# When the last loads of a residual block may go out between its stores

## The chip, the cores and the metric

The kernel runs on the eight cores of one Trainium2 chip. Each core works on its own four images out of 32, and no core waits for another. The metric is the device time in microseconds of the slowest core. All rows of the profile are of the slowest core of one profiled execution.

## The reference

A bottleneck block on images of 56 x 56 pixels and 512 channels, float32:

```
h = relu(bn1(group_conv1x1(x, w1)))      # 512 -> 128 channels, 8 groups
h = channel_shuffle(h, 8)
h = bn3(bn2(depthwise3x3(h)))
out = relu(x + bn4(group_conv1x1(h, w2)))  # 128 -> 512 channels, 8 groups
```

The input `x` is needed twice, for the first convolution and for the sum at the end. Per core, 25.7 MB are read and 25.7 MB are written.

## The kernel before

The four images of a core are cut into 18 chunks of 14 rows or 7 rows (`CHUNKS`). Chunks 0, 1, 16 and 17 have 7 rows ("halves", 784 KB each), the other fourteen have 14 rows ("units", 1568 KB each). In memory each partition's part of a chunk lies together, so that a chunk is one transfer of 128 long rows.

A chunk keeps one place in the on-chip buffer `x_sb` from its load to its store: the last ReLU writes the result over the input, and the store sends it off from there. `x_sb` holds 14 units, which is chunks 0 to 14 (`RESIDENT` is 15). The three late chunks 15, 16 and 17 are put where early ones were: chunk 15 over chunks 0 and 1, chunks 16 and 17 over the halves of chunk 2 (`PLACE`, `displaced`). A late chunk can therefore be loaded only when the chunks below it have been stored.

The arithmetic of a chunk runs over all engines. TensorE makes the first convolution (L493), ScalarE its ReLU (L347), VectorE the nine taps of the depthwise convolution (L442) with the centre tap on ScalarE or VectorE (L357, L430), ScalarE puts `x` and the bias into PSUM (L367, "seed"), TensorE adds the second convolution (L505), and ScalarE writes the last ReLU back to `x_sb` (L373). The order on TensorE and ScalarE is the list `TURNS`; a first convolution runs three to six chunks ahead of its chunk's second one (`LEADS`).

All transfers go out from SyncE (SP), in one queue and in the order that the block `sync` writes out:

- loads 0 to 14, each from the fourth on when the load three before it has landed;
- stores 0 to 3; store 3 waits until store 0 has landed (`OUTSTANDING` is 3, `STORES_FIRST` is 4);
- loads 15, 16 and 17 (L280 and L281), each when the stores of the chunks that it displaces have landed (L257 and L258);
- stores 4 to 17. Stores 4, 5 and 6 wait for loads 15, 16 and 17, one each (L274 and L275); from store 7 on a store waits until the store three before it has landed (L276 and L277). Every store also waits for the last ReLU of its chunk (L263).

A store goes out as one transfer; those of chunks 9 to 14 are cut in two (`store_parts`). A transfer adds 16 to its semaphore, one for each DMA engine that is done with its part; a wait for 16 ends when the slowest of them has landed. At the end SP waits for all stores (L283).

Of the kernel before, what the change touches and what calls it, by code (L numbers as in the profile page):

```python
# [40 lines left out]
N_CHUNKS, N_GROUPS = len(CHUNKS), len(GROUP_CHUNKS)  # L41
# [6 lines left out]
STORES_FIRST = 4  # L48
# [43 lines left out]
RESIDENT = next(c for c in range(1, N_CHUNKS) if PLACE[c] == 0)  # L92


def displaced(c):

    lo, hi = PLACE[c], PLACE[c] + KC * pixels(c)
    return [b for b in range(RESIDENT) if PLACE[b] < hi and lo < PLACE[b] + KC * pixels(b)] if c >= RESIDENT else []
# [52 lines left out]
def store_parts(c):  # L151

    return [(0, KC // 2), (KC // 2, KC)] if N_CHUNKS // 2 <= c < N_CHUNKS - 3 else [(0, KC)]


def build(nc, x, consts, out):
    ctx = ExitStack()
    with ctx:
# [3 lines left out]
        def sem(name):  # L162
            return ctx.enter_context(nc.semaphore(name))
# [24 lines left out]
        loaded = [sem(f"loaded{c}") for c in range(N_CHUNKS)]  # L188
        stored = [sem(f"stored{c}") for c in range(N_CHUNKS)]
# [23 lines left out]
        def dram(buf, c, lo=0, hi=KC):  # L213

            whole = buf[first_pixel(c) * C:(first_pixel(c) + pixels(c)) * C].rearrange("(p f) -> p f", p=P)
            return whole[:, lo * pixels(c):hi * pixels(c)]

        def on_chip(c, lo=0, hi=KC):
            return x_sb[:, PLACE[c] + lo * pixels(c):PLACE[c] + hi * pixels(c)]
# [34 lines left out]
        @block.sync  # L254
        def _(sp):
            def load(c):
                for b in displaced(c):  # L257
                    sp.wait_ge(stored[b], 16 * len(store_parts(b)))  # L258
                sp.dma_start(on_chip(c), dram(x, c)).then_inc(loaded[c], 16)  # L259

            def store(c):
                for lo, hi in store_parts(c):
                    sp.wait_ge(out_ready, c * KC + hi)  # L263
                    sp.dma_start(dram(out, c, lo, hi), on_chip(c, lo, hi)).then_inc(stored[c], 16)

            sp.dma_start(const_sb[:, :], consts).then_inc(consts_in, 16)  # L266
            for c in range(RESIDENT):
                if c >= OUTSTANDING:
                    sp.wait_ge(loaded[c - OUTSTANDING], 16)
                if c == RESIDENT - 1:  # L270
                    sp.wait_ge(w2_ready, 1)
                load(c)
            for c in range(N_CHUNKS):
                if STORES_FIRST <= c < STORES_FIRST + OUTSTANDING:  # L274
                    sp.wait_ge(loaded[RESIDENT + c - STORES_FIRST], 16)  # L275
                elif c >= OUTSTANDING:  # L276
                    sp.wait_ge(stored[c - OUTSTANDING], 16 * len(store_parts(c - OUTSTANDING)))  # L277
                store(c)
                if c == STORES_FIRST - 1:
                    for late in range(RESIDENT, N_CHUNKS):  # L280
                        load(late)  # L281
            for c in range(N_CHUNKS):
                sp.wait_ge(stored[c], 16 * len(store_parts(c)))  # L283
# [289 lines left out]
```

## Time and profile before

| | us |
|---|---|
| three runs | 161.58, 160.97, 161.55 |
| median | 161.55 |
| the profiled execution, its own time | 160.73 |
| its span, slowest core (core 2) | 159.0 |
| spans of the eight cores | 156.5 to 159.0 |

The span goes from the first to the last instruction of the core; the time of an execution is 1.7 us longer here. "PE" is TensorE's matmul unit, "PEld" its weight load, "DVE" VectorE, "ACT" ScalarE, "POOL" GpSimd, "SPq" the queue of SyncE. L259 is line 259 of the kernel. "Share" of DMA is the mean busy share of the core's sixteen DMA engines.

### The profile page before, as it was taken

What the parts mean: (1) busy time and instruction counts of PE and PEld (TensorE: products, weight loads), DVE (VectorE), ACT (ScalarE), POOL (GpSimd) and SP (SyncE); (2) the same over time, 40 slices, a digit from 0 to 9 for tenths busy, and PEclk for the clock granted to TensorE, in tenths of its full rate; (3) what the DMA queues carried; (4) which work ended last, traced back from release to release, by engine and by line L of the source; (5) the groups of instructions that cost most, each with busy time, mean ns of one, the idle gap of its engine ahead of it and who ended that gap; (6) DMA issues with size and microseconds to landing.
All of it is one profiled execution on the core that took longest, in us unless ns stands there. A gap on an engine that the chain in (4) does not pass through costs nothing.

```text
span 159.0 us, 1650 instructions; the slowest of 8 cores (156.5 to 159.0 us)
## 1 busy us (share of the span) xinstructions
PE 128.7 (81%) x528; PEld 55.4 (35%) x528; DVE 126.1 (79%) x136; ACT 126.6 (80%) x172; POOL 7.8 (5%) x30
## 2 busy tenths in 40 slices
PE   6261987899899795799999949999999999989100
PEld 2000432234344241454453525544443444433000
DVE  1419589999999999999999999999999999700000
ACT  3033299989999999199999994999999999999200
POOL 4382000000000000000000000000000000000000
PEclk9999999999999999599999996999999999999855
DMA  5899999999999999999999999999999999999981
GB/s 90 238 323 325 341 322 325 353 353 325 334 355 331 338 339 341 347 336 426 361 211 246 334 276 420 401 360 347 344 344 335 350 350 350 349 357 369 330 347 54
DMA packets 6199, 51.59 MB, mean 324 GB/s; under 512 B 688, under 2 KB 816, under 8 KB 3376
## 3 DMA queue, kind: packets, MB, share of 16 engines
q1 hardware_dynamic: 6192, 51.50, 96.0%
q8 instruction: 4, 0.07, 0.2%
q14 instruction: 3, 0.02, 0.1%
HBM read 25.81 MB, written 25.69 MB: 324 GB/s over the span
## 4 chain that ended last, share of the span: by engine, by line
DVE 38%; ACT 22%; issue 15%; DMA 9%; PE 8%; SPq 1%; DVEq 0%; ACTq 0%
DVE s_sb L442 36%; ACT ps L367 12%; DMA x_sb<-x 9%; ACT x_sb L373 8%; PE ps L505 6%; PE ps L493 2%; ACT r_sb L347 2%; DVE s_sb L430 1%; ACT s_sb L357 1%; SPq L259 1%; SPq L266 0%; DVEq L449 0%; ACTq L366 0%
## 5 line engine op out<-in xcount | busy, mean ns | idle before, releaser
L442 DVE SCALAR_TENSOR_TENSOR s_sb<-r_sb,const_sb,s_sb 128x770 f32<-128x770 f32 (+11 forms) x112 | 118.9, 1123 | 8.8 <-ACT s_sb L357 5.4
L505 PE MATMUL ps<-s_sb,w_sb 128*128 128x392 f32 x256 | 97.7, 524 | 9.0 <-DVE s_sb L442 4.7
L505 PEld LDWEIGHTS ps<-s_sb,w_sb 128*128 128x128 f32 x256 | 46.2, 195 | 61.0 <-ACT ps L367 20.7
L367 ACT ACTIVATE ps<-x_sb,work_sb 128x784 f32<-128x784 f32 (+1 forms) x72 | 65.7, 912 | 0.0
L373 ACT ACTIVATE x_sb<-ps 128x784 f32<-128x784 f32 (+1 forms) x72 | 57.0, 813 | 5.9 <-PE ps L505 5.9
L493 PE MATMUL ps<-x_sb,const_sb 128*32 128x392 f32 x256 | 27.4, 544 | 8.7 <-DMA x_sb<-x 8.7
L347 ACT ACTIVATE r_sb<-ps,work_sb 128x784 f32<-128x784 f32 (+1 forms) x18 | 17.4, 966 | 13.6 <-PE ps L493 13.6
L493 PEld LDWEIGHTS ps<-x_sb,const_sb 128*32 128x32 f32 x256 | 6.8, 114 | 26.4 <-issue 16.6
L357 ACT ACTIVATE s_sb<-r_sb,work_sb,const_sb 128x784 f32<-128x784 f32 (+2 forms) x7 | 8.0, 1139 | 0.2
L430 DVE TENSOR_SCALAR s_sb<-r_sb,const_sb,work_sb 128x784 f32<-128x784 f32 (+2 forms) x7 | 5.2, 742 | 0.0
L512 PE MATMUL ps<-s_sb 1*128 1x512 bf16 x8 | 3.6, 626 | 1.4 <-POOL s_sb L298 1.4
L403 DVE TENSOR_SCALAR sq_in<-const_sb 128x7 f32<-128x7 f32 x1 | 0.2, 171 | 3.0 <-DMA const_sb<-consts 3.0
L326 POOL TENSOR_SCALAR x_sb<-x_sb,work_sb 128x128 f32<-128x128 f32 x4 | 2.4, 618 | 0.1
L512 PEld LDWEIGHTS ps<-s_sb 1*128 1x128 bf16 x8 | 1.0, 135 | 3.0 <-issue 1.7
L483 PEld LDWEIGHTS ps<-x_sb 128*128 128x128 f32 x8 | 1.5, 283 | 1.3 <-issue 1.3
L334 ACT ACT_TABLE_LOAD x1 | 1.3, 1283 | 0.8 <-PEq L559 0.8
L483 PE MATMUL ps<-x_sb 128*128 128x128 f32 x8 | 1.7, 377 | 0.0
L323 POOL COPY x_sb<-const_sb 64x16 f32<-64x16 f32 x8 | 1.6, 194 | 0.5
L334 ACT ACTIVATE sq_out<-sq_in 128x7 f32<-128x7 f32 x1 | 0.2, 208 | 1.2 <-DVE sq_in L403 1.2
L338 ACT COPY w_sb<-ps 128x512 f32<-128x512 f32 x1 | 0.6, 575 | 0.0
L298 POOL MEMSET s_sb<- 1x512 bf16 x1 | 0.5, 514 | 0.3 <-POOLq L559 0.3
L329 POOL TENSOR_TENSOR work_sb<-work_sb,const_sb 128x4 f32<-128x4 f32 x1 | 0.5, 522 | 0.1
(28 smaller groups left out, 6.0 us busy)
## 6 DMA issues: line engine op xcount, KB each, us to landing
x_sb<-x SPq DMA_DIRECT2D x14, 1568.0 KB, 14.6
out<-x_sb SPq DMA_DIRECT2D x16, 784.0 KB, 12.2
out<-x_sb SPq DMA_DIRECT2D x8, 1568.0 KB, 13.5
x_sb<-x SPq DMA_DIRECT2D x4, 784.0 KB, 10.9
const_sb<-consts SPq DMA_DIRECT2D x1, 117.5 KB, 2.2
```

The costliest lines, as they stand in the source:

```text
L323: nc.gpsimd.tensor_copy(dst[:, :, at:at + 2], w2_dense[half, k]).then_inc(tables, 1)
L326: nc.gpsimd.tensor_scalar(diagonal[:, k], ident, scale4[:, k:k + 1], None, ALU.mult)\
L347: nc.scalar.activation(by_bank(r_rows(image, lo, hi)), pair(t), ACT.Relu, bias=bias1, scale=scale1).then_inc(r_ready, 1)
L357: nc.scalar.activation(s_of_group(g), r_rows(*group_rows(g)), ACT.Identity, bias=beta, scale=tap_column(0, 0)).then_inc(centred_act, 1)
L367: nc.scalar.activation(pair(t), by_bank(on_chip(c, k, k + 1)), ACT.Identity, bias=bias4[:, k:k + 1]).then_inc(seeded, 1)
L373: nc.scalar.activation(by_bank(on_chip(c, k, k + 1)), pair(t), ACT.Relu).then_inc(out_ready, 1)
L430: nc.vector.tensor_scalar(s_of_group(g), r_rows(*group_rows(g)), tap_column(0, 0), beta, ALU.mult, ALU.add).then_inc(centred_dve, 1)
L442: nc.vector.scalar_tensor_tensor(dst, rows(r_rows(image, lo + dr, hi + dr), dc), tap_column(dr, dc), dst, ALU.mult, ALU.add).then_inc(done, 1)
L483: last = nc.tensor.matmul(ps[:, 2 * (t % PAIRS), k * P:(k + 1) * P], w2_wide[:, k * P:(k + 1) * P], diagonal[:, k], start=(k == 0), stop=T ...
L493: last = nc.tensor.matmul(bank(t, h)[2 * MID * k:2 * MID * (k + 1)], w1_sb[:, k], x_sb[:, at:at + HALF], start=True, stop=True)
L505: last = nc.tensor.matmul(bank(t, h), w2_sb[:, k * P:(k + 1) * P], s_of(c, h * HALF, (h + 1) * HALF), start=False, stop=True, skip_group_c ...
L512: nc.tensor.matmul(ps[:, b], zeros[0:1, 0:P], zeros[:, :], start=True, stop=True).then_inc(banks_open, 1)
```

## The change

SP waits until store 3 has landed before it issues loads 15, 16 and 17; and stores 4, 5 and 6 each wait for load 17 (`N_CHUNKS - 1`) in place of loads 15, 16 and 17. Store 4 thus goes out when the last of the three loads has landed, and 5 and 6 follow without a further wait for a load. All other lines stay.

```diff
             for c in range(N_CHUNKS):
                 if STORES_FIRST <= c < STORES_FIRST + OUTSTANDING:
-                    sp.wait_ge(loaded[RESIDENT + c - STORES_FIRST], 16)
+                    sp.wait_ge(loaded[N_CHUNKS - 1], 16)
                 elif c >= OUTSTANDING:
                     sp.wait_ge(stored[c - OUTSTANDING], 16 * len(store_parts(c - OUTSTANDING)))
                 store(c)
                 if c == STORES_FIRST - 1:
+                    sp.wait_ge(stored[c], 16 * len(store_parts(c)))
                     for late in range(RESIDENT, N_CHUNKS):
                         load(late)
```

## Rows read from the trace of the kernel before

**Rows 1.** The page: busy time by engine, and the transfer queue.

```profile
PE 128.7 (81%) x528; PEld 55.4 (35%) x528; DVE 126.1 (79%) x136; ACT 126.6 (80%) x172; POOL 7.8 (5%) x30
...
q1 hardware_dynamic: 6192, 51.50, 96.0%
```

**Rows 2.** The chain that ended last, its last piece (start us, us, what).

```profile
147.81 0.50 ACT x_sb L373
```

**Rows 3.** Issues of SP (start us, us, line): constants, loads 0, 5, 14, store 3, ...

```profile
0.80 0.38 SPq L266 DMA_DIRECT2D const_sb<-consts  x1
1.23 0.89 SPq L259 DMA_DIRECT2D x_sb<-x  x2
...
15.92 0.33 SPq L259 DMA_DIRECT2D x_sb<-x  x1
...
60.35 0.33 SPq L259 DMA_DIRECT2D x_sb<-x  x1
...
75.21 0.33 SPq L264 DMA_DIRECT2D out<-x_sb  x1
77.67 0.34 SPq L259 DMA_DIRECT2D x_sb<-x  x1
...
94.05 0.34 SPq L264 DMA_DIRECT2D out<-x_sb  x1
...
99.12 0.33 SPq L264 DMA_DIRECT2D out<-x_sb  x1
...
150.42 0.33 SPq L264 DMA_DIRECT2D out<-x_sb  x1
```

**Rows 4.** Us to landing: constants, load 14, store 3, store 6, store 17.

```profile
const_sb<-consts SPq DMA_DIRECT2D x1, 117.5 KB, 2.2
...
x_sb<-x SPq DMA_DIRECT2D x1, 1568.0 KB, 12.9
...
out<-x_sb SPq DMA_DIRECT2D x1, 1568.0 KB, 14.2
...
out<-x_sb SPq DMA_DIRECT2D x1, 1568.0 KB, 13.5
...
out<-x_sb SPq DMA_DIRECT2D x1, 784.0 KB, 8.1
```

**Rows 5.** Waits of SP, whole run: us in total, times, longest.

```profile
SPq L264 <- DMA x_sb<-x: 12.9, 3, 8.6
SPq L263 <- ACT x_sb L373: 10.9, 4, 4.8
```

**Rows 6.** Stretches: busy us by engine; TensorE's clock, DMA share, GB/s end the line.

```profile
0.00:1.70 1.70, 0.34 (x1) 0.12 (x2) 0.00 (x0) 0.91 (x1) 1.10 (x7) 1.00 0.00 0
...
16.00:60.00 44.00, 39.62 (x216) 16.38 (x216) 41.47 (x41) 39.96 (x54) 0.00 (x0) 1.00 1.00 338
...
70.50:75.00 4.50, 4.50 (x26) 1.99 (x25) 4.50 (x4) 4.50 (x6) 0.00 (x0) 1.00 1.01 422
...
78.50:87.00 8.50, 8.50 (x50) 3.75 (x49) 8.36 (x6) 8.50 (x12) 0.00 (x0) 1.00 1.02 236
87.00:90.00 3.00, 3.00 (x10) 1.72 (x11) 3.00 (x3) 3.00 (x5) 0.00 (x0) 1.00 1.02 376
90.00:95.50 5.50, 3.43 (x10) 1.56 (x9) 5.50 (x4) 5.50 (x8) 0.00 (x0) 0.95 0.92 271
96.50:101.00 4.50, 4.50 (x12) 2.53 (x11) 4.39 (x4) 3.31 (x5) 0.00 (x0) 0.79 1.01 431
101.00:104.00 3.00, 3.00 (x10) 1.71 (x9) 3.00 (x3) 3.00 (x5) 0.00 (x0) 1.00 1.05 376
104.00:148.00 44.00, 43.09 (x138) 18.26 (x136) 33.75 (x44) 43.79 (x65) 0.00 (x0) 1.00 1.01 350
...
152.00:158.60 6.60, 0.00 (x0) 0.00 (x0) 0.00 (x0) 0.00 (x0) 0.00 (x0) 0.50 0.45 184
```

**Rows 7.** TensorE's instructions in order of time: the first convolution of chunk 15.

```profile
107.17 1.52 PE L493 MATMUL ps<-x_sb,const_sb 128*32 128x392 f32 x16
```

## The prediction

> **What bounds the kernel now.** I read four views, in this order: the page's busy shares, the issues of SP (the one engine that issues transfers) with their landings, a table of rates by stretch, and the waits.
>
> The busy shares first [rows 1]. PE, DVE and ACT are each near 80% of the span and the printed chain runs mostly through them, but the transfer queue fills 96.0% of sixteen DMA engines. Which one sets the end shows in the last stretch: the last arithmetic, a ReLU on ACT, starts at 147.81 us and takes 0.50 [rows 2], and the last store, issued at 150.42, lands 8.1 us later, at 158.5 [rows 3, 4]. From 148 us on only stores run. They are not late because arithmetic was late: the last store, issued 2 us after that ReLU, waited for the store three before it to land (the program's own limit of three in flight), not for data. So the end is that of the transfers, and any time in which the DMA engines stand idle or run slowly in mid-kernel comes out at the end, unless arithmetic is caught up with. Arithmetic is close behind: SP waits four times, 10.9 us in all, for ACT ahead of a store [rows 5]; but with other stores in flight the engines do not run dry then (share 1.01 from 104 to 148 us, [rows 6]).
>
> The issues and landings give the stretch that the change touches. Adding "us to landing" to an issue gives the time when the slowest of the sixteen engines is done [rows 3, 4]. Load 14 lands at 60.35 + 12.9 = 73.2; store 3 at 75.21 + 14.2 = 89.4; load 15, issued at 77.67, at 94.05, where store 4 that waits for it is issued; load 17 at 99.1, where store 6 is issued; store 6 itself at 99.12 + 13.5 = 112.6. One queue serves all of them in the order of issue, so I take the kernel as three legs of this slowest engine: stores 0 to 3 from 73.2 to 89.4 (16.2 us), loads 15 to 17 to 99.1 (9.7 us), stores 4 to 17 to 158.5 (59.4 us).
>
> The rates [rows 6] say what is wrong with the first leg. When loads give way to stores at 70.5 us, the rate is 422 GB/s for some 5 us; from 78.5 to 87.0 it is 236, although the DMA engines count as fully busy. Then it comes back. When loads give way to stores the second time, at 96.5, the rate is 431, then 376, then 350 for 44 us, with no such dip. The dip begins 0.8 us after load 15 was issued at 77.67, while stores 2 and 3 are still in the queue ahead of it. The same three units of data (a unit is a 14-row chunk, 1.61 MB; stores 0 to 3 are two halves and two units) take 112.6 - 99.1 = 13.5 us in stores 4 to 6, against 16.2 in stores 0 to 3.
>
> **The change part by part.** All of it is in SP's own queue; no engine's arithmetic, no transfer and no byte is added or taken away.
>
> *The wait for store 3 ahead of the late loads.* Today load 15 waits for stores 0 and 1, and loads 16 and 17 for store 2. Afterwards it waits until store 3 has landed. Load 15 is then not in the queue behind stores 2 and 3. If its presence makes the dip, the first leg takes 13.5 us as stores 4 to 6 do, and store 3 lands at 73.2 + 13.5 = 86.7, a gain of 2.7 us. If the dip is something else, the leg stays at 16.2 and the gain is nothing: these are the two ends. I take 86.7, since the second hand-over, equal in all but the late loads, has no dip.
>
> *The first standstill.* With nothing queued behind store 3, each DMA engine stops when its part is done, and restarts with load 15. What a restart costs shows only at the kernel's beginning: the constants are issued at 0.80, nothing moves before 1.7, and they have landed 2.2 us after the issue [rows 3, 4, 6]. So a restart costs from 1.0 us (first packet) to 2.2; I take 1.0, because the engines work again from the first packet on. The Trainium skill's page "DMA: Bandwidth & Descriptors" (section "Anatomy of one DMA", written of transfers that GpSimd issues) has a fixed cost near 2.0 us for each DMA, most of it the confirmation that the data landed; the 2.2 us of the constants look like it. By that rule two standstills would cost 4.0 us where I count 2.0, and the sum would be 2.0 us more; it speaks against the change.
>
> *The late loads from a standing start.* These are two units, 3.21 MB. The fast end is the streaming rate of 338 GB/s between 16 and 60 us [rows 6]: 9.5 us and 1.0 for the restart, 10.5. The slow end is the kernel's own beginning, where loads 0 to 2 are also two halves and one unit: first issue at 1.23, last landing at 15.92, where SP goes on with load 5 [rows 3], 14.7 us. Which of the two a restart in mid-kernel resembles no row shows: the empty queue resembles the beginning, the place in the kernel the stream. I take the middle, 12.6: the loads land at 86.7 + 12.6 = 99.3, against 99.1 today. Nobody misses them: load 15's first reader is the first convolution at 107.17 us [rows 7], a cover of 8 us.
>
> *The second standstill.* Store 4 today is issued at 94.05, when load 15 has landed, and its engines go on from load 17 with little idle time (share 0.92 from 90.0 to 95.5, [rows 6]). Afterwards it is issued at 99.3 and moves at 100.3. The price is 1.0 us (2.2 at the upper end), and the idle time of those engines that were done early. Behind that wait stand stores 5 and 6, whose own waits for loads 16 and 17 (part of 12.9 us in three waits, [rows 5]) then cost nothing; no arithmetic waits for a store, since chunks 4 to 14 keep their place to the end.
>
> *The last leg and its tail.* Stores 4 to 17 are 13 units, 20.87 MB. With all engines starting together I take the rates of the second hand-over [rows 6]: 4.5 us at 431 GB/s (1.94 MB), 3.0 at 376 (1.13 MB), the remaining 17.80 MB at 350 in 50.9 us: 58.4 us. To it comes the tail in which some engines are done and others not. Today it costs 6.6 us at 184 GB/s for 1.21 MB, which at 350 take 3.5: 3.1 us. A standstill lets the late engines catch up, so part of this tail moves to the middle and is not paid at the end. The bounds are 0 and 3.1; I take 1.0, nearer to the lower one because the spread then has only one leg in which to grow. 58.4 + 1.0 = 59.4, as today.
>
> The sum: 86.7 + 12.6 + 1.0 + 59.4 = 159.7 against 158.5, or 1.2 us later. The profiled execution took 160.73 us for a span of 159.0, so 161.9; the median of the three runs, 161.55, lies 0.8 above the profiled one, so I say **162.7**.
>
> **The rivals.**
> *The dip stays.* If stores 2 and 3 are slow for another reason than the loads behind them, the 2.7 us are not gained: 1.2 + 2.7 = 3.9 later, 165.5. For it: the dip sits in stores that were issued before load 15 and are served ahead of it. Against it: no dip after the second hand-over.
> *Faster: the loads run at full stream.* One mechanism, in the second leg: if the restart is at 338 GB/s at once, the leg takes 10.5 and not 12.6, and the time is 2.1 less: 0.9 earlier, 160.6. At 376 GB/s, the rate around 88 us, it is 8.5 + 1.0 = 9.5: 1.9 earlier, 159.7. It ends on the faster side once the leg, restart included, is under 10.6 us. Against it stands the kernel's beginning.
> *The tail isn't repaid.* If the engines drift apart again in the stores, the tail costs 3.1 again: 2.1 more, 3.3 later, 164.8.
> *A standstill costs more than the first packet.* At 2.2 us each, both together cost 2.4 more: 3.6 later, 165.1. The same page's 2.0 us would give 2.0 more, 164.7.
>
> **How the numbers follow.** A measurement of this kernel can tell about 0.5%, 0.8 us. My forecast (dip gone, loads between their bounds, the tail mostly repaid) has 0.45; over its bounds, 10.5 to 14.7 for the loads, it runs from 0.9 earlier to 3.3 later, 160.6 to 164.8. The dip stays: 0.17. Full stream or better: 0.20. The tail isn't repaid: 0.10. The dearer standstill: 0.08. Within the forecast some four tenths lie within 0.8 us of no change, 0.18; with 0.04 from the rivals that is 0.22. Faster is 0.18 from full stream and 0.02 from the forecast's edge, 0.20. The rest, 0.58, is slower. The range leaves a tenth at each side: from 160.3 (inside the full-stream case) to 166.0 (just over the case in which the dip stays).
>
> **What would show it.** In the profile after: no stretch of stores under 300 GB/s before store 3 lands, near 86.7 us; load 15 issued at that landing, and about 1 us without a packet; the three loads landed 12.6 us after; store 4 issued in the same instant, near 99.3, then the 431 GB/s again; a shorter tail, so that the DMA share from 152 us on falls steeply and not over 6 us. I would be wrong if stores 2 and 3 crawl as before with no load behind them, if the loads take less than 10.6 or more than 14.7 us, or if arithmetic starts to wait for loads 15 to 17.

## The result and the profile after

The changed kernel takes 163.75 us (median of five runs, 163.37 to 163.97), the kernel before 161.04 beside it (160.65 to 161.58): a ratio of 1.0157, with a 95% interval of 1.013 to 1.0183. It is 2.7 us slower; 1.2 were forecast, and 163.75 lies within the range of 160.3 to 166.0. The profiled execution took 163.62 us, its slowest core, core 2 again, 161.8.

The page after: the arithmetic is the same, the share of the transfer queue has fallen from 96.0% [rows 1] to 92.9%.

```profile
span 161.8 us, 1650 instructions; the slowest of 8 cores (157.3 to 161.8 us)
PE 128.0 (79%) x528; PEld 54.9 (34%) x528; DVE 126.0 (78%) x136; ACT 126.6 (78%) x172; POOL 8.1 (5%) x30
...
q1 hardware_dynamic: 6192, 51.50, 92.9%
```

The share counts the time that packets took: 152.6 us before (96.0% of 159.0), 150.3 after (92.9% of 161.8). The same bytes took the engines 2.3 us less, and their idle time rose by 5.1 us, from 6.4 to 11.5.

The issues of SP after (start us, us, line), in the order of [rows 3]: load 14, store 3, load 15, store 4, store 6, store 17.

```profile
59.63 0.33 SPq L259 DMA_DIRECT2D x_sb<-x  x1
...
76.01 0.33 SPq L264 DMA_DIRECT2D out<-x_sb  x1
86.63 0.34 SPq L259 DMA_DIRECT2D x_sb<-x  x1
...
99.89 0.34 SPq L264 DMA_DIRECT2D out<-x_sb  x1
...
100.81 0.87 SPq L264 DMA_DIRECT2D out<-x_sb  x1
...
153.17 0.33 SPq L264 DMA_DIRECT2D out<-x_sb  x1
```

Their us to landing, as in [rows 4]: load 14, store 3, load 17 (issued at 87.50), store 4, store 6, store 17.

```profile
x_sb<-x SPq DMA_DIRECT2D x1, 1568.0 KB, 14.2
...
out<-x_sb SPq DMA_DIRECT2D x1, 1568.0 KB, 10.6
...
x_sb<-x SPq DMA_DIRECT2D x1, 784.0 KB, 12.4
...
out<-x_sb SPq DMA_DIRECT2D x1, 1568.0 KB, 5.7
...
out<-x_sb SPq DMA_DIRECT2D x1, 1568.0 KB, 14.3
...
out<-x_sb SPq DMA_DIRECT2D x1, 784.0 KB, 8.2
```

The three legs read from them: stores 0 to 3 from 73.8 to 86.6 (12.8 us, 16.2 before), loads 15 to 17 to 99.9 (13.3, 9.7 before), stores 4 to 17 to 161.4 (61.5, 59.4 before). What the first leg gained the second gave back, and the third is 2.1 us longer.

The stretches after (columns as in [rows 6]; TensorE's clock, DMA share and GB/s end the line):

```profile
78.50:82.00 3.50, 3.50 (x23) 1.47 (x22) 3.46 (x3) 3.50 (x5) 0.00 (x0) 1.00 1.03 358
82.00:86.70 4.70, 4.70 (x21) 2.26 (x23) 4.60 (x4) 4.70 (x7) 0.00 (x0) 1.00 0.42 160
86.70:88.50 1.80, 1.80 (x19) 0.69 (x12) 1.80 (x2) 1.80 (x4) 0.00 (x0) 1.00 0.00 0
88.50:96.00 7.50, 5.59 (x17) 2.81 (x16) 7.50 (x5) 7.50 (x10) 0.00 (x0) 1.00 0.93 295
96.00:98.40 2.40, 2.40 (x9) 1.34 (x8) 2.37 (x2) 1.88 (x3) 0.00 (x0) 1.00 0.96 392
98.40:99.90 1.50, 1.50 (x6) 0.94 (x5) 1.40 (x3) 1.50 (x3) 0.00 (x0) 1.00 0.12 50
99.90:100.70 0.80, 0.80 (x4) 0.38 (x4) 0.80 (x2) 0.80 (x2) 0.00 (x0) 1.00 0.00 0
100.70:105.20 4.50, 4.50 (x14) 2.30 (x13) 4.50 (x4) 4.50 (x7) 0.00 (x0) 1.00 1.06 427
...
104.00:148.00 44.00, 42.27 (x135) 17.70 (x133) 34.38 (x44) 43.27 (x63) 0.00 (x0) 1.00 1.01 349
152.00:158.60 6.60, 0.00 (x0) 0.00 (x0) 0.00 (x0) 0.00 (x0) 0.00 (x0) 0.50 0.97 372
158.60:161.40 2.80, 0.00 (x0) 0.00 (x0) 0.00 (x0) 0.00 (x0) 0.00 (x0) 0.50 0.19 78
```

Where the kernel before ran at 236 GB/s, stores now run at 358: the slow stretch is gone. In its place stand two holes, one from 86.6 on with 1.9 us in which no packet moves, one around 99.9 with 0.8; ahead of each, engines that are done wait for the slowest (shares 0.42 and 0.12). Load 15's first reader starts at 106.35, 10 us after its landing at 96.0, and SP's waits for ACT at L263 fall from 10.9 us [rows 5] to 1.4, so the loss does not come from arithmetic.

### The profile page after: what moved, and what is told of

The parts are those of the page before. It is cut to its first block, busy times and chain, and to the rows that moved or that the text cites. A ratio compares the mean times of both kernels' runs of the same rounds, so it can differ in the third digit from the quotient of the medians.

```text
span 161.8 us, 1650 instructions; the slowest of 8 cores (157.3 to 161.8 us)
## 1 busy us (share of the span) xinstructions
PE 128.0 (79%) x528; PEld 54.9 (34%) x528; DVE 126.0 (78%) x136; ACT 126.6 (78%) x172; POOL 8.1 (5%) x30
## 3 DMA queue, kind: packets, MB, share of 16 engines
q1 hardware_dynamic: 6192, 51.50, 92.9%
## 4 chain that ended last, share of the span: by engine, by line
DVE 37%; ACT 23%; issue 15%; DMA 9%; PE 6%; SPq 1%; DVEq 0%; ACTq 0%
DVE s_sb L443 36%; ACT ps L368 12%; DMA x_sb<-x 9%; ACT x_sb L374 8%; PE ps L506 4%; PE ps L494 2%; ACT r_sb L348 1%; DVE s_sb L431 1%; ACT s_sb L358 1%; SPq L259 1%; SPq L266 0%; DVEq L450 0%; ACTq L367 0%
## 5 line engine op out<-in xcount | busy, mean ns | idle before, releaser
L506 PE MATMUL ps<-s_sb,w_sb 128*128 128x392 f32 x256 | 96.4, 518 | 9.0 <-DVE s_sb L443 4.7
L506 PEld LDWEIGHTS ps<-s_sb,w_sb 128*128 128x128 f32 x256 | 45.3, 192 | 60.6 <-ACT ps L368 21.6
## 6 DMA issues: line engine op xcount, KB each, us to landing
out<-x_sb SPq DMA_DIRECT2D x8, 1568.0 KB, 13.7
```

Source lines behind the costliest of these rows:

```text
L506: last = nc.tensor.matmul(bank(t, h), w2_sb[:, k * P:(k + 1) * P], s_of(c, h * HALF, (h + 1) * HALF), start=False, stop=True, skip_group_c ...
```

## The experiments

Beside them the kernel before took 162.35 to 162.40 us, not 161.04; the expectations count from 161.0, so only differences can be held against them. Ratios are to the kernel before, with 95% intervals, and differences in us are worked out from them. Theory A is mine from the prediction: loads queued behind stores cost time, and so does each standstill, with a price of its own. B puts the loss on one of the waits or on the engines' drift. C takes the slow stretch for no loss at all: the loads are being read ahead of their turn.

**The two waits, one by one.** The first half of the change alone:

```diff
                 if c == STORES_FIRST - 1:
+                    sp.wait_ge(stored[c], 16 * len(store_parts(c)))
                     for late in range(RESIDENT, N_CHUNKS):
```

> Only the first half of the change: the late loads wait until store 3 has landed, stores 4 to 6 wait for loads 15 to 17 one each as before. If the two waits have separate prices (theory A), this keeps the gain in the first leg (2.7 us) and the longer load leg (3.6 us), and not the second standstill: about 161.9 us, 0.9 over the kernel before, no stretch of stores under 300 GB/s. If the whole loss hangs on the first wait (theory B), 163.7. If the slow stretch is nothing but the loads' bytes read ahead, so that separating them neither gains nor loses but for the restart (theory C), 162 to 162.5.

Measured: 163.02 us, ratio 1.0042 (1.0021 to 1.0062), 0.7 us slower, near theory A's 0.9 and under theory C's 1.0 to 1.5. The second half alone:

```diff
-                    sp.wait_ge(loaded[RESIDENT + c - STORES_FIRST], 16)
+                    sp.wait_ge(loaded[N_CHUNKS - 1], 16)
```

> Only the second half: the late loads go out as in the kernel before, stores 4 to 6 wait for load 17. Theory A (separate prices): the slow stretch stays, load 17 lands near 99 us, store 4 is issued there and lands 5.5 us later; 162.5 to 163.0 us. Theory B (all of the loss from the first wait): 161.0 to 161.3.

Measured: 164.76 us, ratio 1.0142 (1.0111 to 1.0173), 2.3 us slower, where theory A had 1.5 to 2.0. The two ratios multiply to 1.0185, just above the 1.0157 (1.013 to 1.0183) of the whole change: separate prices, and most of the loss is the second wait's. Its stretches, slowest core:

```profile
98.00:100.90 2.90, 2.90 (x10) 1.72 (x9) 2.80 (x4) 2.59 (x4) 0.00 (x0) 0.97 0.29 121
100.90:101.70 0.80, 0.80 (x4) 0.43 (x3) 0.80 (x1) 0.80 (x2) 0.00 (x0) 1.00 0.00 0
101.70:106.20 4.50, 4.50 (x15) 2.21 (x13) 4.50 (x5) 4.50 (x7) 0.00 (x0) 1.00 1.04 421
```

Until load 17 has landed on the slowest engine, at 100.9, the engines are busy for 0.29 of 2.9 us: 2.1 us idle on the mean of them. The restart adds 0.8.

**No wait for loads at all.** Stores 4 to 6 wait only for the store three before each, with the first wait and without it.

```diff
-                if STORES_FIRST <= c < STORES_FIRST + OUTSTANDING:
-                    sp.wait_ge(loaded[...], 16)
-                elif c >= OUTSTANDING:
+                if c >= OUTSTANDING:
```

> The late loads wait for store 3; stores 4 to 6 wait for no load, only for the store three before each, so that they stand in the queue right behind load 17. Theory A: one standstill and no second one, not even the partial idle time of the kernel before ahead of store 4 (share 0.92 from 90.0 to 95.5 us): 161.0 to 161.5 us. Theory B: 163 or more.

> The kernel before, but stores 4 to 6 wait for no load, only for the store three before each. Stores queued behind loads did not slow the loads between 60 and 70 us (334 GB/s). Theory A: the slow stretch stays, the idle share between 90 and 95.5 us goes: 160.5 to 160.8 us. If the wait for the loads was of use in the kernel before (it keeps reads and writes apart), 161.5 or more.

Measured: 162.90 us, ratio 1.004 (1.0015 to 1.0064), and 162.44, ratio 1.0003 (0.9983 to 1.0024). Neither differs from its partner with the waits (1.0042, and the kernel before itself). Both expectations of theory A promised a little too much: the share of 0.92 ahead of store 4 in the kernel before costs nothing that can be measured.

The two differ in the first wait alone (1.004 / 1.0003, 0.6 us over all executions), and in the profiled ones the slowest core has a span of 160.8 us in both. Their transfer queues, with the wait and without it, and last that of the second wait alone (span 163.0):

```profile
q1 hardware_dynamic: 6192, 51.50, 95.1%
q1 hardware_dynamic: 6192, 51.50, 96.6%
q1 hardware_dynamic: 6192, 51.50, 95.3%
```

The packets took 152.9, 155.3 and 155.3 us; the engines were idle for 7.9, 5.5 and 7.7 us. So the first wait saves the engines 2.4 us on the same bytes and costs them 2.4 us of idle time. Against the kernel without any wait, whose time is that of the kernel before, the second wait saves nothing and costs 2.2. These are single executions; the means over the eight cores give the same picture (2.9 saved and 2.6 lost by the first wait, nothing saved and 2.1 lost by the second).

**Half of the second wait.** Store 4 waits for load 16, with load 17 still in the queue:

```diff
-                    sp.wait_ge(loaded[RESIDENT + c - STORES_FIRST], 16)
+                    sp.wait_ge(loaded[max(RESIDENT + c - STORES_FIRST, N_CHUNKS - 2)], 16)
```

> The kernel before, but store 4 waits for load 16 in place of load 15 (stores 5 and 6 wait for loads 16 and 17, as before). Store 4 is then issued some 3 us later than in the kernel before and some 2 us sooner than when it waits for load 17, with only load 17 left in the queue. If the price of the second wait is the idle time of engines that have run out of work (theory A), it is between the two: 0.5 to 1.5 us over the kernel before. If it is the mere order of reads and writes at the hand-over that counts, not the idle time, it is near 0 or near the full 2.3.

Measured: 162.95 us, ratio 1.0052 (1.0027 to 1.0077), 0.8 us. The idle time is 6.6 us (95.9% of 161.3), between the 5.5 without a wait and the 7.7 with the full one. The price goes with the idle time and is not that of a strict order of reads and writes.

**What the slow stretch is.** The late loads cut to 32 KB each, in the kernel before and in the changed one:

```diff
-                sp.dma_start(on_chip(c), dram(x, c)).then_inc(loaded[c], 16)
+                n = KC * pixels(c) if c < RESIDENT else 64
+                sp.dma_start(on_chip(c)[:, 0:n], dram(x, c)[:, 0:n]).then_inc(loaded[c], 16)
```

> The kernel before with the three late loads cut to 64 values of each partition, 32 KB each, in place of 784 and 1568 KB; chunks 15 to 17 are then computed from what lies in their place. The instructions, their order and their waits are the same. If the slow stretch comes from the bytes of the loads read while stores are still being written (theory C), stores 2 and 3 run at 350 GB/s and store 3 lands near 86.7. If a load in the queue behind stores slows them whatever its size (theory A in its strictest form), the rate from 78.5 us on is near 236 again. The time falls by 9 us of transfers either way, until arithmetic, which ends at 148, holds the end.

> The changed kernel with the three late loads cut to 32 KB each, as above; chunks 15 to 17 are computed from what lies in their place. The two standstills stand alone: from the landing of store 3 to that of load 17 about 3 us (1.0 to the first packet, 1 to 2 for the landing), and from there 1.0 us to the first packet of store 4, which lands 5.6 us after its issue as in the changed kernel. If the slow first packets of load 15 on half of the cores (1.9 us after the issue) come from the other core's loads that run at the same time, they go to 1.0 here.

One execution each: 155.19 and 154.78 us; the first is held by arithmetic at the end. Its stores, ahead of a tiny load that was issued at 78.43 us:

```profile
75.00:78.50 3.50, 3.50 (x12) 1.84 (x10) 3.50 (x3) 3.50 (x6) 0.00 (x0) 1.00 1.07 414
78.50:82.00 3.50, 3.50 (x23) 1.61 (x23) 3.46 (x3) 3.50 (x5) 0.00 (x0) 1.00 1.02 344
```

344 GB/s where the kernel before has 236 in the same place. So it is not a load's presence behind the stores that slows them, but its bytes: theory A in its strict form falls. The second has the standstill by itself (core 0; load 15 issued at 85.69, store 4 at 91.10):

```profile
85.70:86.60 0.90, 0.90 (x3) 0.58 (x4) 0.90 (x1) 0.90 (x2) 0.00 (x0) 1.00 0.00 0
86.60:87.60 1.00, 1.00 (x4) 0.57 (x3) 1.00 (x2) 1.00 (x2) 0.00 (x0) 1.00 0.17 33
...
91.10:91.90 0.80, 0.04 (x1) 0.00 (x0) 0.80 (x1) 0.80 (x2) 0.00 (x0) 1.00 0.00 0
```

From an issue to the first packet 1.0 us pass for the load and 0.8 for the store; the three tiny loads took 5.4 us from the first issue to the last landing on this core and 3.3 to 4.1 on the others, not the 3 expected. Load 15's first packet comes 1.0 us after its issue on all eight cores, where in the changed kernel it takes 1.0 on five and 1.9 to 2.3 on three, so the slow start comes with the bytes of large loads, as expected. That they are another core's is not shown.

**One store more ahead of the loads.**

```diff
-STORES_FIRST = 4
+STORES_FIRST = 5
```

> The kernel before, but the late loads go out after store 4 and stores 5 to 7 wait for them, so that one store more stands in the queue ahead of load 15, which is issued at the same 78 us. If the slow stretch is the place or the time of stores 2 and 3, it stays from 78.5 to 87 and store 4 runs at 350 GB/s. If it comes from the loads queued behind (theory A), it begins at the same time and either lasts until the last store ahead of load 15 is done, some 93 us, and the time rises by 1 to 2 us; or (theory C) it ends when a fixed amount has been read ahead, some 1 MB, and the time stays.

Measured: 162.53 us, ratio 1.0013 (0.9984 to 1.0043). Load 15 was issued at 78.65, as early as before, but the slow stretch came 6 us later:

```profile
78.50:84.00 5.50, 4.39 (x14) 2.59 (x15) 5.46 (x4) 4.86 (x7) 0.00 (x0) 1.00 1.03 356
84.00:92.00 8.00, 8.00 (x36) 3.74 (x34) 7.90 (x6) 8.00 (x11) 0.00 (x0) 1.00 1.01 216
92.00:95.00 3.00, 0.32 (x2) 0.26 (x2) 3.00 (x3) 2.97 (x4) 0.00 (x0) 0.88 0.94 342
```

It goes with the load's turn in the queue, on all cores alike, not with its issue and not with stores 2 and 3: here too the last store ahead of the large loads is the slow one. The time stays, as theory C has it, but that does not speak against theory A: the stretch has moved and is as long as before, so a loss in it would be the same too. I had expected the stretch to begin at the same time; it did not.

**A later issue without a standstill.** The late loads wait for store 2 (so that store 3 is still moving), or for the first half of store 3, which then goes out in two parts; stores 4 to 6 as in the kernel before.

```diff
                 if c == STORES_FIRST - 1:
+                    sp.wait_ge(stored[c - 1], 16 * len(store_parts(c - 1)))
                     for late in range(RESIDENT, N_CHUNKS):
```

> The late loads wait until store 2 has landed, not store 3; stores 4 to 6 wait for loads 15 to 17 one each as before. Store 2 lands some 83 us after the start on the slowest DMA engine, where the others are in the middle of store 3, so that load 15 is queued behind a few us of stores and nothing stands still. If the slow stretch comes from loads queued behind stores (theory A), it shrinks to what is left of store 3, store 3 lands near 87, load 17 near 97, and the time is 1 to 2 us under the kernel before. If the slow stretch is only reading ahead of time, paid back in the load leg (theory C), the time is that of the kernel before within 0.5 us.

> Store 3 goes out in two parts, and the late loads wait until its first part has landed; stores 4 to 6 as before. Load 15 then has at most half a store ahead of it, 2.3 us of writing. If what is gained by waiting for store 2 (0.9 us) is the shorter time in which loads and stores share the memory (theory A), and its limit is the restart of 1 to 2 us, this lies between waiting for store 2 and waiting for store 3: 0.9 us under to 0.7 us over the kernel before. If store 2 was only a lucky place, it is 0.7 over.

Measured: 161.71 us, ratio 0.9946 (0.9923 to 0.997), 0.9 us faster than the kernel before, and 161.87, ratio 0.9969 (0.994 to 0.9998), 0.5 us faster. Theory C allowed 0.5 us for the first, theory A said 1 to 2; the result lies between them. The first beats both kernels of this study. Load 15 goes out at 84.27 on its slowest core, and the stores' slow stretch is still there, 196 GB/s for 5 us in place of 236 for 8.5:

```profile
84.30:89.30 5.00, 5.00 (x27) 2.12 (x26) 4.90 (x4) 5.00 (x7) 0.00 (x0) 1.00 0.91 196
89.30:100.40 11.10, 9.19 (x23) 4.67 (x22) 10.96 (x8) 9.49 (x13) 0.00 (x0) 0.85 0.96 301
```

Core 4 of this run shows that the stretch needs no load in a core's own queue. Its issue of load 15, and its stores ahead of that (us from this core's start):

```profile
85.81 0.34 SPq L259 DMA_DIRECT2D x_sb<-x  x1
```

```profile
80.00:82.50 2.50, 1.85 (x6) 1.15 (x7) 2.46 (x3) 2.03 (x4) 0.00 (x0) 1.00 1.04 361
83.50:85.80 2.30, 2.30 (x9) 1.22 (x7) 2.20 (x3) 2.13 (x4) 0.00 (x0) 1.00 0.96 175
```

Its stores fall to 175 GB/s some 2 us before its own load goes out. The other cores issued theirs between 82.3 and 84.3, each counted from its own start, so loads of other cores are the likely cause. What a core's own loads add is not separated by any run.

Last, the good first wait with the second one behind it (stores 4 to 6 on load 17):

> The late loads wait for store 2, and stores 4 to 6 wait for load 17. If the second wait has a price of its own whatever stands ahead of it (theory A), it costs the same 2.3 us on top of the 0.9 us gained: 1.2 to 1.6 us over the kernel before. If the price of the second wait depends on how far the engines have drifted apart before it (theory B), it is under 1 us over the kernel before.

Measured: 164.01 us, ratio 1.0116 (1.0088 to 1.0144): 1.9 us over the kernel before and 2.8 over its partner (1.0116 / 0.9946 = 1.017). Behind the wait for store 3 it costs 1.9 (1.0157 / 1.0042 = 1.0115). So the second wait costs 1.9 to 2.8 us, whichever of the three first waits stands ahead of it.

**The legs side by side.** Issues plus us to landing on the slowest DMA engine, mean over the eight cores of each profiled execution, in us (the rows "before" and "changed" are of the executions shown further up):

| kernel | stores 0 to 3 | loads 15 to 17 | both | stores 4 to 17 |
|---|---|---|---|---|
| before | 16.6 | 9.5 | 26.1 | 58.4 |
| first wait only | 12.6 | 13.7 | 26.3 | 59.1 |
| second wait only | 16.5 | 9.4 | 25.9 | 61.3 |
| changed (both) | 12.7 | 12.7 | 25.4 | 61.0 |
| late loads on store 2 | 15.0 | 10.5 | 25.5 | 58.6 |
| on store 2, second wait | 14.4 | 11.1 | 25.5 | 61.3 |

The first column varies by 4 us, the sum with the second column by 0.9. The last column has two values, near 59 and near 61, and it is the second wait that sets it.

A leg ends with the slowest engine and hides what the early ones have done by then. What was still to move shows it: the kernel before from the landing of store 3 and from that of load 17 on, then the changed one from the same two landings, slowest cores:

```profile
89.40:159.00 69.60, 55.62 (x170) 24.89 (x168) 48.21 (x54) 56.64 (x81) 0.00 (x0) 0.91 0.95 333
99.10:159.00 59.90, 47.99 (x153) 21.11 (x151) 38.65 (x47) 48.78 (x71) 0.00 (x0) 0.92 0.94 333
86.60:161.80 75.20, 57.76 (x192) 25.77 (x184) 51.65 (x55) 60.15 (x85) 0.00 (x0) 0.93 0.91 321
99.90:161.80 61.90, 46.37 (x147) 19.89 (x146) 38.48 (x47) 47.37 (x69) 0.00 (x0) 0.92 0.96 338
```

The late loads and stores 4 to 17 are 24.1 MB, stores 4 to 17 alone 20.9. Before, 23.2 and 19.9 MB were left (333 GB/s times 69.6 and 59.9 us): at each hand-over some 0.9 MB of the next leg had already gone out on engines that were done early. Afterwards all of it was left, 24.1 and 20.9. At 350 GB/s such a head start is worth 2.6 us, and each of the two waits gives one up.

## Why the prediction came out as it did

- *What bounds the kernel* held: the experiments' times follow the transfers, but for those with tiny loads, and in the changed kernel load 15 landed 10 us ahead of its first reader.
- *The wait for store 3*: the slow stretch went, and store 3 landed at 86.6 where 86.7 was said. That the stretch was lost time held too: without it the packets took 2.3 us less in the changed kernel and 2.4 less in the pair that differs in the first wait alone, near the 2.7 forecast. Theory C, that nothing is lost, does not fit this, and hardly the 0.9 us gained by waiting for store 2. But the gain did not come out at the end, as the wait itself cost as much in idle time. Why stores run slowly then is open: it takes the bytes of large loads, and those of other cores seem to be enough; no packet record shows what is being read at that time. The rival "the dip stays" fell.
- *The first standstill and the loads*: 12.6 us from a middle between two bounds, 13.3 measured. My terms for the first wait came to -2.7 + 2.9 = +0.2 us, and alone it costs 0.7. The size was near by luck, as it was the middle of two bounds, neither of which is what happened: the load leg was long because the loads had lost their head start, and the restart took 1.9 us on core 2 where I said 1.0 (1.0 on five cores). The idle time of the engines that were done with their stores early has no term of its own here.
- *The second standstill, the last leg and its tail* is the step that failed in size. I put 1.0 + 59.4 = 60.4 us from the landing of load 17, and 61.5 were measured; of the 1.7 us by which the profiled end came later than forecast (161.4 for 159.7), this is 1.1 and the load leg 0.7. The restart was right (0.8 for 1.0). The idle time of the engines that were done early I named and gave no price, because the tail was to repay it. The tail repaid a part: before, the engines were idle for 0.55 of the last 6.6 us, 3.6 us [rows 6]; after, for 0.03 of 6.6 and 0.81 of 2.8 us, 2.5 in all. By my own reckoning at 350 GB/s the tail was 1.8 us, where I took 1.0 and it had been 3.1. The second wait alone costs 2.3 us by its own run, against 1.0 in my sum, and this is most of the 1.5 us between 1.2 and 2.7. The range held this because it reached up to the cases of a dip that stays and of a dearer restart; the price of the engines done early was missing from the sum.
- *The rival "full stream"* fell: its condition was a load leg under 10.6 us. "The tail isn't repaid" and "a standstill costs more" each held in part: 1.8 us lies between 1.0 and 3.1, and the dearer price is that of idle engines, not of the first packet or a landing.
- The rule of the Trainium skill's page "DMA: Bandwidth & Descriptors" (section "Anatomy of one DMA"), a fixed 2.0 us for each DMA, would have given 164.7, or 3.2 us later, where 2.7 later was measured and 1.2 was my sum: it was the nearer one. But a standstill here has 0.8 to 1.9 us without a packet, and its net price was 0.7 us at the first wait, where the slow stretch goes with it, and 2.3 at the second, so no single figure fits both.

## What to carry to other kernels

A slow stretch of transfers can be lost time and still not be worth removing: here 2.4 us were saved and the wait that saved them idled the engines for 2.4. Price the engines that are done early, not the restart alone, and compare the sum of two legs, not one. Where the transfers set the end, do not let the queue run empty: a wait on the last of several transfers idles every engine that is done early, and a wait on the one before it costs less (here 0.8 us against 2.3). To hold loads back from stores, wait for the store before the last one, so that one is still moving when the loads come in; here that gained 0.9 us.

## What the runs showed of the hardware

- Stores just ahead of large loads ran at 196 to 236 GB/s, with the DMA engines counted as busy, and ahead of a 32 KB load at 344. On one core it was 175 before that core had issued its load.
- Stores that followed loads ran at 421 to 431 GB/s for some 4.5 us, at both hand-overs of the kernel before and, behind a standstill, at the second one of the changed kernel; later, with no loads about, at 349 to 358.
- After the same wait cores restart unequally. Core 3 of the changed kernel issued load 15 soonest after its own start (85.03) and moved its first packets 0.9 us later; core 2, at 86.63, had to wait 1.9 us. Core 3 has the shortest span, 157.3 us, core 2 the longest, 161.8. Core 3's issue, and its stretches around it:

```profile
85.03 0.34 SPq L259 DMA_DIRECT2D x_sb<-x  x1
```

```profile
85.00:85.90 0.90, 0.90 (x16) 0.26 (x8) 0.90 (x2) 0.90 (x2) 0.00 (x0) 1.00 0.00 0
85.90:86.90 1.00, 1.00 (x10) 0.49 (x3) 1.00 (x2) 1.00 (x2) 0.00 (x0) 1.00 1.27 201
```
